# The second attention's residual and gated projection summed in PSUM, partial sums added through PSUM, and a reordered end of the loop

**Trace summary.** The page is one execution under the profiler, slowest core; times in us unless marked ns, Lnnn a source line. Parts: engine busy times, 40 slices in busy tenths (PEclk is TensorE's granted clock), DMA queues, the critical chain, the costliest instruction groups (busy, mean ns, idle before and its releaser), DMA issues.

```text
span 436.6 us, 7643 instructions
## 1 busy us (share of the span) xinstructions
PE 298.9 (68%) x2447; PEld 215.1 (49%) x2447; DVE 296.9 (68%) x1264; ACT 162.3 (37%) x361; POOL 215.2 (49%) x325
## 2 busy tenths in 40 slices
PE   3878771125999997318688877888831137999867
PEld 1667640013667764304466656665510114887644
DVE  2589768789856533558558988875488898884134
ACT  2656612330344343101366666655113402334302
POOL 3355446004757787873645664431330016577760
PEclk9989955557899999858599999999975558999998
DMA  5375579750114634677900000470100001111137
GB/s 154 96 268 219 218 285 317 211 169 26 54 38 121 174 109 130 186 218 227 391 22 2 26 26 27 136 204 26 50 0 0 1 0 46 27 42 42 43 105 222
DMA packets 42141, 50.82 MB, mean 116 GB/s; under 512 B 3907, under 2 KB 26006, under 8 KB 42102
## 3 DMA queue, kind: packets, MB, share of 16 engines
q1 hardware_dynamic: 38518, 43.61, 31.9%
q0 software_dynamic: 3584, 6.73, 5.2%
HBM read 29.89 MB, written 20.43 MB: 115 GB/s over the span
## 4 chain that ended last, share of the span: by engine, by line
DVE 31%; POOL 24%; PE 22%; issue 16%; DMA 4%; ACT 2%; SPq 0%; DVEq 0%; POOLq 0%; ACTq 0%
POOL y_rows L672 9%; POOL arena L656 7%; PE psum L932 4%; DVE junk L1491 4%; DVE row_max L1697 4%; POOL y_rank L672 3%; PE psum L1086 3%; PE psum L1103 3%; DVE arena L1571 2%; DVE prob L1706 2%; PE psum L1273 2%; DVE z L1321 2%; POOL rstd L494 2%; DMA mod_b<-mod_rows 2%; PE psum L1145 2%
## 5 line engine op out<-in xcount | busy, mean ns | idle before, releaser
L656 POOL DMA_INDIRECT arena<-h_rows,row_idx x56 | 54.5, 972 | 81.4 <-DVE row_idx L1590 66.2
L802 ACT ACTIVATE arena<-psum,vec_cols 128x512 f32<-128x512 f32 (+1 forms) x64 | 38.1, 603 | 62.4 <-PE psum L1086 61.7
L1103 PE MATMUL psum<-w,arena 128*128 128x128 f32 (+1 forms) x448 | 54.8, 278 | 2.8 <-ACT arena L802 2.8
L1103 PEld LDWEIGHTS psum<-w,arena 128*128 128x128 f32 (+1 forms) x448 | 50.7, 182 | 6.7 <-issue 5.5
L1086 PE MATMUL psum<-xgT,w 128*128 128x512 f32 (+1 forms) x128 | 50.9, 544 | 1.3 <-ACT xgT L796 0.8
L494 POOL TENSOR_TENSOR rstd<-var_eps,minus_half 128x2 f32<-128x2 f32 x32 | 22.7, 710 | 55.8 <-DVE var_eps L1313 55.5
L672 POOL DMA_INDIRECT y_rows<-o_e,row_idx x32 | 39.5, 1233 | 9.8 <-issue 9.8
L1145 PE MATMUL psum<-w_att,ident 128*128 128x384 f32 x80 | 33.2, 560 | 15.9 <-POOL sent L695 15.9
L1571 DVE TENSOR_SCALAR arena<-iota_t,lo 128x128 bf16<-128x128 bf16 x256 | 43.7, 272 | 0.1
L1086 PEld LDWEIGHTS psum<-xgT,w 128*128 128x128 f32 x128 | 24.6, 202 | 19.5 <-issue 16.5
L1041 PE MATMUL psum<-count,same 128*128 128x3 bf16 x30 | 5.6, 187 | 40.6 <-DVE junk L1491 40.6
(11 more groups left out here) (267 smaller groups left out, 712.0 us busy)
## 6 DMA issues: line engine op xcount, KB each, us to landing
y_rows<-zeros SPq DMA_DIRECT2D x8, 1024.0 KB, 4.7
mod_b<-mod_rows SPq DMA_DIRECT2D x2, 1536.0 KB, 10.9
h_rows<-h SPq DMA_DIRECT2D x24, 128.0 KB, 1.9
w<-in_L_ffn_W SPq DMA_DIRECT2D x1, 2048.0 KB, 11.2
w<-in_L_ffn_W SPq DMA_DIRECT2D x2, 1024.0 KB, 6.6
y_rank<-zeros SPq DMA_DIRECT2D x2, 1024.0 KB, 13.0
h_rows<-zeros SPq DMA_DIRECT2D x2, 1024.0 KB, 14.8
x<-in_L_attn_x SPq DMA_DIRECT2D x4, 256.0 KB, 3.9
```

The costliest lines, as they stand in the source:

```text
L656: g.indirect_dma_start(out=xg[0:m, e % LOOK, j, :], out_offset=None, in_=h_dram[l], in_offset=bass.IndirectOffsetOnAxis(ap=row_idx[0:m, e, ...
L802: g.activation(hid[:, (e + 1) % 2, c, 0:w], hid_bank[(FC * u + c) % 3][:, 0:w], fn, bias=vec_cols[:, k:k + 1]).then_inc(s_hid_ready, 1)
L1103: ins = g.matmul(o, hid[:, e % 2, c, j * P:j * P + m], w2[l][:, e, c, :], start=(c == 0), stop=(c == FC - 1))
```

**Timings so far.**

| what | value |
|---|---|
| median of 3 runs | 437.4 us (436.35 to 438.12) |
| time of the profiled execution | 438.31 us |
| its span, first to last instruction | 436.6 us |
| busy: TensorE, VectorE, ScalarE, GpSimd | 298.9, 296.9, 162.3, 215.2 us |
| `add_part` on VectorE (L1424, y<-y,w, 128x2048 f32) | 5 times 2.292 us, from 153.3 to 190.4 us |
| indirect scatter on GpSimd (L672, y_rows) | 32 times, mean 1.233 us |
| TensorE projection of the second attention (L1228), VectorE gating (L1727) and addition to x (L1730) | 16 times each, means of one instruction 0.323, 0.285 and 0.484 us |
| maximum over the scores (L1697), two in succession in the second attention | starts at 268.66 and 280.18 us |
| GpSimd's scale and shift of a batch (L613, L614) | means 0.733 and 0.728 us |
| TensorE busy and granted clock, 260 to 310 us | 40.72 of 50 us, 1.00 |
| granted clock, 310 to 330 and 330 to 345 us | 0.80 and 0.50 |

**Reference program.**

```python
# layer 0 experts: every expert takes its 512 best tokens; outputs are added by token
G, I = top_k(sigmoid(xt @ Wg).T, k)
out = (gelu(xt[I] @ W1 + b1) @ W2 + b2) * G[..., None]
x = x + gb * zeros.at[I].add(out)
# layer 1 attention: blocks of 64 tokens, 16 heads of 8
h = layernorm(x) * (1 + ca) + sa
q, k, v = split(h @ W_qkv.T + b_qkv)
x = x + ga * (softmax(q k^T) v @ W_out.T + b_out)
# layer 1 experts: every token takes its top 2 experts
h = layernorm(x) * (1 + cb) + sb
gates, ids = top_k(softmax(h @ Wr + br), 2)
```

**Modification.**

- Second attention: `w_gated` on GpSimd multiplies the output matrix by the batch's gate; `proj` makes three matmuls into one PSUM group (gated projection, gated bias by a row of ones, x by the identity), and ScalarE copies the sum to x. GpSimd's `x_bias` and VectorE's gating and addition are gone.
- First expert layer: ScalarE copies every partial sum to PSUM in four pieces (two banks by turns), and VectorE adds them from there. The last expert's outputs move to banks 6, 7, 0 and 1.
- Both layers: the router's transposition reads the normalised z2; scale and shift are applied by ScalarE when it copies out of PSUM. GpSimd's h2 is kept for the gathers.
- After the last batch: three steps of the loop fewer, most of the idle matmuls removed, and the top-2 routing in two halves of 8 tiles; the search reads its transposed values straight from PSUM.

```diff
-SUM_BANK = (0, 1, 7, 2, 3, 4, 5, 6)
+LAST_BANK = (6, 7, 0, 1)
+SUM_BANK = (1, 4, 5, 2, 3, 6, 7, 0)
...
-                    pool.wait_ge(s_t2_done, u - 1)
                 pool.wait_ge(s_mod_in[l], 16)
                 hb = h2[:, b % 2]
                 cb = mod_b[l][:, b:b + 1, CB, :].to_broadcast([P, TB, D])
                 sh = mod_b[l][:, b:b + 1, SB_, :].to_broadcast([P, TB, D])
-                link(g.tensor_tensor(z2[:, b % 2], z2[:, b % 2], cb, ALU.mult))
-                g.tensor_tensor(hb, z2[:, b % 2], sh, ALU.add).then_inc(s_h2_ready, 1)
+                link(g.tensor_tensor(hb, z2[:, b % 2], cb, ALU.mult))
+                g.tensor_tensor(hb, hb, sh, ALU.add).then_inc(s_h2_ready, 1)
...
-            def x_bias(b):
-                pool.wait_ge(s_z_ready, B + b + 1)
+            def w_gated(b):
+                pool.wait_ge(s_wT_ready, 1)
                 pool.wait_ge(s_bg_ready, 1)
-                g.tensor_tensor(batch_tiles(x, b), batch_tiles(x, b),
-                                bo_ga[:, b:b + 1, :].to_broadcast([P, TB, D]), ALU.add).then_inc(s_xb_ready, 1)
+                if b >= 2:
+                    pool.wait_ge(s_pr_done, TB * (b - 1))
+                g.tensor_tensor(w_ga[:, b % 2, :], w_outT[:], mod_b[1][:, b, GA, :], ALU.mult).then_inc(s_wg_ready, 1)
...
-                g.copy(h2T[:, u % 2, :], src).then_inc(s_h2T_ready, 1)
+                l, b = u // B, u % B
+                g.activation(h2T[:, u % 2, :], src, ACT.Identity, scale=shift_scale[:, l, 3, b:b + 1],
+                             bias=shift_scale[:, l, 2, b:b + 1]).then_inc(s_h2T_ready, 1)
...
+            def stage_part(e):
+                if e == 1:
+                    act.wait_ge(s_slot_free, E)
+                act.wait_ge(s_part_in[e], 16)
+                for q in range(4):
+                    n = 4 * (e - 1) + q
+                    if n >= 2:
+                        act.wait_ge(s_add_done, n - 1)
+                    g.copy(bank[4 + n % 2].rearrange("p (i d) -> p i d", d=D), part[e][:, 4 * q:4 * q + 4, :]
+                           ).then_inc(s_stage_ready, 1)
...
+                        if l == 0 and e + 1 >= E - 2:
+                            stage_part(e + 1 - (E - 3))
...
+            for e in range(3, E - 2):
+                stage_part(e)
...
+            def x_local(u):
+                act.wait_ge(s_pr_done, u + 1)
+                g.copy(x[:, u, :], bank[7][:, 0:P]).then_inc(s_xl_ready, 1)
...
+            for st in range(B + 3):
+                if st == B + 2:
+                    gate_exp(0)
                 if 0 <= st - 3 < B:
                     lo_(TB * (st - 3))
                 if 0 <= st - 1 < B:
...
                     lraw_(TB * (st - 3) + 1)
                 if 0 <= st - 1 < B:
                     lqk_(st - 1)
+                if 0 <= st - 3 < B:
+                    x_local(TB * (st - 3))
...
+                    x_local(TB * (st - 3) + 1)
+                if st == B + 1:
+                    h2T_(2 * B - 3)
                 if 0 <= st - 1 < B:
                     vg_(st - 1)
-            act.wait_ge(s_ex_in, 1)
-            g.activation(ex[:], lg[:], ACT.Exp).then_inc(s_ex_ready, 1)
+            h2T_(2 * B - 1)
+            gate_exp(1)
...
-                pe.wait_ge(s_h2_ready, u + 1)
+                pe.wait_ge(s_z2_ready, u + 1)
...
-                transposes(dst, [h2[:, b % 2, t, :] for t in range(TB)]).then_inc(s_t2_done, 1)
+                transposes(dst, [z2[:, b % 2, t, :] for t in range(TB)]).then_inc(s_t2_done, 1)
...
-                        o = bank[4 + j][0:m, 0:D]
+                        o = bank[LAST_BANK[j]][0:m, 0:D]
...
-                    pe.wait_ge(s_ap_ready, u)
+                    pe.wait_ge(s_xl_ready, u)
                 transposes(bank[7][:, 0:P], [o_blk[:, u % 2, :]]).then_inc(s_lo_done, 1)
             def proj(u):
+                b = u // TB
+                pe.wait_ge(s_wg_ready, b + 1)
                 pe.wait_ge(s_lo_ready, u + 1)
-                g.matmul(bank[7][:, 0:P], oT[:, u % 2, :], w_outT[:], start=True, stop=True
-                         ).then_inc(s_pr_done, 1)
-            for st in range(B + 6):
+                g.matmul(bank[7][:, 0:P], oT[:, u % 2, :], w_ga[:, b % 2, :], start=True, stop=False)
+                g.matmul(bank[7][:, 0:P], ones[0:1, :], bo_ga[0:1, b, :], start=False, stop=False)
+                g.matmul(bank[7][:, 0:P], ident[:], x[:, u, :], start=False, stop=True).then_inc(s_pr_done, 1)
...
+            for st in range(B + 4):
                 if 0 <= st - 2 < B:
                     lscores(st - 2)
                 if 0 <= st - 3 < B:
                     lo(TB * (st - 3))
+                if st == B + 2:
+                    logits(1, B - 3)
...
-                if st - 1 >= B:
-                    keep_warm(3 if st - 1 == B else 2, bank[1])
+                    if st < 3:
+                        keep_warm(1, bank[6])
+                if st - 1 == B:
+                    keep_warm(3, bank[1])
...
+            t2(1, B - 1)
+            logits(1, B - 1)
...
-                dve.wait_ge(s_part_in[e], 16)
-                g.tensor_tensor(y[:], y[:], part[e][:], ALU.add).then_inc(s_part_ready, 1)
-                dve.wait_ge(s_part_ready, e)
+                else:
+                    dve.wait_ge(s_add_done, 4 * (e - 1))
+                for q in range(4):
+                    n = 4 * (e - 1) + q
+                    dve.wait_ge(s_stage_ready, n + 1)
+                    g.tensor_tensor(y[:, 4 * q:4 * q + 4, :], y[:, 4 * q:4 * q + 4, :],
+                                    bank[4 + n % 2].rearrange("p (i d) -> p i d", d=D), ALU.add).then_inc(s_add_done, 1)
+                if e == E - 3:
+                    dve.wait_ge(s_add_done, 4 * e)
...
+            def top2_exponents(i0, i1):
+                r, c = tok_r[:, i0:i1], lg[:, i0:i1, :]
+                dve.wait_ge(s_lg_ready, B + i1 // TB)
+                link(g.tensor_reduce(r, c, AX_X, ALU.max))
+                g.tensor_tensor(c, c, r.unsqueeze(2).to_broadcast([P, i1 - i0, E]), ALU.subtract).then_inc(s_ex_in, 1)
+            def top2_probs(i0, i1):
+                r, exs = tok_r[:, i0:i1], ex[:, i0:i1, :]
+                dve.wait_ge(s_ex_ready, 2 if i0 == 0 else 3)
+                link(g.tensor_reduce(r, exs, AX_X, ALU.add))
+                link(g.reciprocal(r, r))
+                link(g.tensor_tensor(exs, exs, r.unsqueeze(2).to_broadcast([P, i1 - i0, E]), ALU.mult))
...
+            def values_top2(i0, i1):
+                def eq(t, c):
+                    return t[:, i0:i1, 4 - c:4 - c + E]
+                r, c, exs, ta, tb = tok_r[:, i0:i1], lg[:, i0:i1, :], ex[:, i0:i1, :], tmp_a[:, i0:i1, :], tmp_b[:, i0:i1, :]
+                second = top8[:, i0:i1, TOPK - 1:TOPK].to_broadcast([P, i1 - i0, E])
...
-                link(g.tensor_copy(valT[:], bank[0][:, 0:P]))
                 valT_i = valT[:].bitcast(I32)
-                link(g.tensor_tensor(bits[:], valT_i, part_i[:, 0:1].to_broadcast([P, P]), ALU.bitwise_and))
+                link(g.tensor_tensor(bits[:], bank[0][:, 0:P].bitcast(I32), part_i[:, 0:1].to_broadcast([P, P]), ALU.bitwise_and))
...
+                    if r == 0:
+                        g.tensor_copy(valT[:], bank[0][:, 0:P])
...
-            def x_local(u):
-                b, t = u // TB, u % TB
-                dve.wait_ge(s_pr_done, u + 1)
-                dve.wait_ge(s_xb_ready, b + 1)
-                g.tensor_tensor(att[:, b % 2, t, :], bank[7][:, 0:P], mod_b[1][:, b, GA, :], ALU.mult
-                                ).then_inc(s_ap_ready, 1)
-                dve.wait_ge(s_ap_ready, u + 1)
-                link(g.tensor_tensor(x[:, u, :], x[:, u, :], att[:, b % 2, t, :], ALU.add))
-            for st in range(B + 6):
+            def local_stats(b):
+                dve.wait_ge(s_xl_ready, TB * (b + 1))
+                layer_stats(3 * B + b)
+            for st in range(B + 3):
...
+                if st == B + 2:
+                    lg_(1, B - 3)
...
+                if st == B + 1:
+                    top2_exponents(0, NT // 2)
+                    lg_(1, B - 4)
+                if st == B + 2:
+                    top2_probs(0, NT // 2)
...
+            lg_(1, B - 2)
+            z2_(1, B - 1)
+            values_top2(0, NT // 2)
+            lg_(1, B - 1)
+            top2_exponents(NT // 2, NT)
+            top2_probs(NT // 2, NT)
+            values_top2(NT // 2, NT)
```

More of the change, by code:

```diff
@@ L114, in adaln_moe_kernel @@
         silu_t = sb("silu_t", [D, 2, B])
-        shift_scale = sb("shift_scale", [D, 2, 2, B])
+        shift_scale = sb("shift_scale", [D, 2, 4, B])
         mod_row = sb("mod_row", [B, 2, 4, D])
@@ L138, in adaln_moe_kernel @@
         att = sb("att", [P, 2, TB, D])
+        w_ga = sb("w_ga", [D, 2, D])
         z2 = sb("z2", [P, 2, TB, D])
@@ L209, in adaln_moe_kernel @@
         o_e = sb("o_e", [P, 2, 4, D])
-        sent = sb("sent", [P, 1])
+        sent = gate_r[:, 0, 0:1]
         y = sb("y", [P, NT, D])
```

(101 more changed lines are left out.)

**After the run.** Slower: a run takes 9.8% more time than it did.

The changed kernel takes 479.8 us (477.21 to 483.55, 4 runs) against 437.41 us: a ratio of 1.0978, 95% interval 1.0892 to 1.1064. It is slower by 42 us, where 12 us less were forecast. The profiled execution took 483.55 us, with a span of 481.8 us.

The account below looks back on a forecast made before the run. It took the end to be set by a path through the first expert layer's end, the second attention loop and the drains. Gains of 6 + 0.5 + 4 + 1.5 + 0.8 = 12.8 us, less 0.4, gave 425 us, range 418 to 431.

Parts of the forecast that it names:

- The shorter tail and the longer wait: Second attention loop: VectorE's 1.5 us less work a batch against a longer wait for the second projection; 0.5 us gained overall.
- the sum: Whole kernel: gains of 6 + 0.5 + 4 + 1.5 + 0.8 = 12.8 us, before 0.4 us off.
- the slower case: Attention loop bound by ScalarE and TensorE, 1.8 us more per batch, other gains absent: about 452 us; chance of slower 0.03.
- Five scatters held by the adds: End of first expert layer: with one add operand in PSUM, five scatters lose 1.7 us each, 8.4 us together.
- 6 us were to arrive: End of first expert layer: of the scatters' 8.4 us, 6 us is gained, as loads of partial sums follow one another.
- the twenty copies fit into ScalarE's idle time: First expert layer: ScalarE's twenty extra copies fit into its idle time; no separate cost given.
- The drains: Second drain gains 4 us from earlier transposition and half the routing before the last logits; first drain gains 1.5 us.
- The shorter start of the searches: Start of the two searches: shorter, gaining 0.8 us.
- a colder TensorE: Whole kernel: 0.4 us taken off the summed gain for a colder TensorE.
- the other terms: Outside the attention loop: 6 us at the first expert layer, 4 and 1.5 in the drains, 0.8 in the searches.

Follow-up runs that it names:

- the last kernel: Changed kernel with the gating two steps later and the two added matmuls left out: 429.25 us (424.33 to 431.08), ratio 0.9728 to the kernel before.
- three variants with the same first layer: Changed kernel with the gating two steps later (438.47 us), with the two added matmuls left out (462.59 us), and with both (429.25 us).

**Why the prediction was wrong.**

The main cause of the 42 us is a wait that the change puts into GpSimd's queue, and no arithmetic. The output matrix is gated per batch into two buffers, so gating batch b has to wait until both projections of batch b-2 are done. In TensorE's program a batch is projected three steps of the loop after its number, so batch b-2 is projected in step b+1; but GpSimd gates batch b at the end of its own step b. It has to stand there until TensorE is through step b+1, and only then gets to the key masks of batch b, the masked copies of the keys that TensorE needs for the scores at the start of step b+2. What had run beside TensorE's step now runs after it. In the profile GpSimd waits six times, 81.9 us in all, and a step lasts 20.0 us instead of 11.3. With the gating moved two steps later, and nothing else altered, the kernel took 438.47 us; with that one wait added to the old kernel, and nothing else, 470.38 instead of 438.75 us.

The masks could not pass the waiting gating in GpSimd's queue: in the trace nothing ran on GpSimd during the six waits, and the masks (1.83 us) follow each released gating, in the first four with x (2.2 us) between. The Trainium skill says the same, PSUM — Partial Sum Buffer, section "Engine vs sequencer instructions": the queues of ScalarE, VectorE and GpSimd are strictly first in, first out. VectorE was held by the same queue, 5.65 us in the step shown, for an rstd that stood behind the masks.

Part of the loss goes through TensorE's clock, which was lower in the steps in which TensorE waited for masks (4.56 us in the one shown): the granted clock over five steps was 0.69 with the wait and 1.00 with the gating moved, and nearly the same 745 and 744 matmul records were busy for 74.3 and 51.9 us. The scores behind the masks took 2.01 us in one and 1.12 us in the other. How much of the 41 us the clock makes was not isolated. The added matmuls lie on the same ring, since the gating waits for the last of them. Leaving both out, and with them the bias and x in the sum, gave 17.2 us beside the wait (479.8 against 462.59) and 9.2 us without it (438.47 against 429.25); that they cost more beside the wait fits this, but the runs of the last kernel spread over 6.8 us.

Point by point, as the prediction put it:

- "The shorter tail and the longer wait roughly cancel; I take 0.5 us over all batches." This is the step that failed. It weighed the durations of the new instructions, VectorE's 1.5 us less against three matmuls and a copy, and put the new gating's own wait at nothing; neither the sum nor the slower case names it. The loop, from first key mask to last row_max, grew from 83.3 to 129.3 us. Even with the wait out of the way the two sides did not cancel as supposed: 85.8 us with three matmuls, 77.6 us with one.
- The strongest way to a slower kernel was named as TensorE and ScalarE becoming the bound, 1.8 us a step. With the wait gone, the chain of waits does run through TensorE for most of a step (about nine of 12.4 us, the added matmuls 1.7 of them, and VectorE waits 3.53 us for ScalarE's copy behind them), and the step is 0.9 us longer: 12.2 against 11.3. It was the smaller of two ways.
- Five scatters held by the adds, 8.4 us. The size held: the 32 scatters take 31.2 instead of 39.5 us. That GpSimd was held by VectorE's reads of two SBUF operands fits the traces: before, each of the five long scatters starts during one of the additions and ends 0.84 us after it, and with one operand in PSUM the longest scatter is 1.008 instead of 2.766 us. It was not tried by itself; the change also cut each addition into four. The Trainium skill, SBUF — State Buffer, section "SBUF: two separate sides", names such a lock: a VectorE operation with two SBUF inputs and a GpSimd operation that reads SBUF exclude each other. The trace agrees, if issuing a scatter, whose row numbers lie in SBUF, counts as such an operation.
- Of that, 6 us were to arrive. From the first gather to the first key mask of the second attention the changed kernel gains 3.6 us, but this did not repeat: its three variants with the same first layer took 105.35, 106.26 and 105.45 us, against 105.67 before. In all four the last scatter starts 86.4 to 88.8 us after the first gather instead of 91.6, so about 3 to 5 us arrive there. GpSimd now waits 3.5 us in front of a scatter for an output of VectorE, which stands behind an addition that waits 4.48 us for ScalarE's copy of a partial sum. That copy starts at 175.64 us, right behind ScalarE's last work on the experts and a table load of 1.28 us; that the twenty copies fit into ScalarE's idle time, as the prediction had it, did not hold there. From the last scatter to the first key mask the four then take 15.6 to 17.6 us instead of 14.1. Why is open.
- The drains, the ends of the two attention pipelines, 4 + 1.5 us. With the gating moved, last row_max to second search takes 29.1 instead of 31.45 us, so 2.3 us; in the changed kernel, with TensorE colder, 32.15 us. The routing behind the last logits gave 1.8 us of this. The first search starts no earlier: 66.42 us before, 66.59 with the gating moved, 67.86 in the changed kernel.
- The shorter start of the searches, 0.8 us, and 0.4 us off for a colder TensorE. From the second search to the first gather behind it the kernel with the gating moved takes 35.3 instead of 35.8 us; from there to the end it loses 1.7 us, 79.8 against 78.1. TensorE's granted clock from 360 to 375 us, just behind that gather, was 0.62 there and 0.89 before. So TensorE's lower clock fits a loss larger than the 0.4 us; what it costs there was not isolated.

So the other terms, 12.3 us in the forecast, were too large as well. With the wait taken away, the trace gains 1.7 us outside the loop of the second attention and loses 2.4 us in it, and the kernel is where it began.

**What to carry to other kernels.**

When a change puts a buffered product into an in-order queue, write down for each engine in which step it makes, uses and releases a buffer, and compare the releasing step with the one in which the producer asks: the depth has to cover that distance, or the producer has to move to the latest step that still serves the user. Here the producer was moved; more buffers were not tried. Then look at what stands behind the wait in that queue. An engine with idle time, as GpSimd had here, can cost the most, if one of its later instructions starts the next step of the loop.

**What the runs showed that was not expected.**

One semaphore wait on an engine that is busy for about half of the loop cost 31.6 us of 438.75, without an instruction added; the prediction had no term for a wait in that queue. Nor did it foresee how far TensorE's granted clock would fall, from 1.00 to 0.76 in that kernel and to 0.69 in the changed one, inside a loop that TensorE had kept at full clock: it took off 0.4 us for a colder TensorE in all.
